# Segment sums of a graph layer: two buckets' matmuls alternate between the column halves of TensorE

## The chip, the cores and the metric

The kernel runs on one core of a Trainium2 chip. The metric is the device time of one execution, in microseconds. Engines are named PE (TensorE; PEld is its weight loads), DVE (VectorE), ACT (ScalarE), POOL (GpSimd) and SP (SyncE). Each engine works through its own program in order and waits on semaphores for the others.

## What is computed

A graph layer on 3,125 nodes of 256 features with 53,125 edges, and behind it a feed-forward layer with 8 experts. What matters here is the first part: per edge a product of the projected node row, a radial row and a factor, and the sums of these over the edges of each node, in 1 + 3 + 5 planes.

```python
_x = x @ W_down + b_down
l0_pair = _x[j] * rbf_r * factor_r
agg0 = segment_sum(l0_pair, i, num_segments=N)
agg1 = segment_sum(l0_pair[:, None, :] * sph_v1, i, num_segments=N)
aggh = segment_sum(l0_pair[:, None, :] * sph_v0, i, num_segments=N)
l0_node = _x * agg0 @ W_up0 + b_up0
l1_node = sum(square(_x[:, None, :] * agg1 @ W_up1), axis=1)
lh_node = sum(square(_x[:, None, :] * aggh @ W_uph), axis=1)
node = concatenate([l0_node, l1_node, lh_node], axis=-1)
h = silu(layernorm(node @ W_n1 + b_n1, ln_g, ln_b))
x = x + h @ W_n2 + b_n2 + x_normed
H = gelu(layernorm(x) @ W1 + b1); probs = softmax(H @ Wg + bg)
out = x + probs[best] * (H @ Wd[best] + bd[best])
```

## The kernel before

**Stages.** Up to about 690 us the edges are projected, multiplied and scattered to DRAM, sorted by node: 98 buckets of 32 nodes, each with 5 slots of 128 edges. From there to about 1245 us the buckets are summed while the node network runs beside them. The rest sorts the nodes by expert and runs the experts.

**A bucket.** `load_bucket` (SP) loads its edges into one of 8 ring buffers. `hot` (DVE, L1171 to L1179) makes the one-hot matrix of its local node numbers (`oh5`, L1173) and multiplies it by the 9 factors of each edge into `ohs` (L1177), in one of two buffers. `sums` (PE, L789 to L797) multiplies, for each of the 5 slots, the 64 features of the edges (the stationary operand, 64 columns wide) by `ohs` (288 columns), and accumulates. Each float32 matmul stands as two records in the trace, so a bucket is ten. The result of an even bucket goes to partitions 0 to 63 of `ps[0]`, that of an odd one to 64 to 127, which is also the half of the array's columns that it uses. `take_sums` (ACT, L614 to L618) copies that half to `agg`.

**A step.** Four buckets are a tile of 128 nodes. `stages` (L309) writes the order of each engine's program: for each of the four buckets of a step first the engine's bucket function, then the stage functions given for that place, each for a tile some steps back (its lag). On PE (`fused`, L863):

```python
stages(pe, sums, (((1, up(0)), (3, turn_x), (4, gate)), ((1, up(1)), (2, turn_h)),
                  ((1, n1), (2, n2)), ((3, lift(0)), (3, lift(1)))),
```

ACT's program has `squares(0)` and `turned_x` behind the first take, `squares(1)` and `turned_h` behind the second, nothing behind the third, two `gelu` and `silu` behind the fourth. DVE's bucket function is `next_hot`, the hot of the *next* bucket; behind the first stands `pairx`, behind the second `norms(0)` and `take_g`, behind the third `norms(1)`, behind the fourth `norm`.

**Who waits for whom in a tile.** `pairx` (L1191) wants all four takes of the tile and makes `nx`. `up` (L806) multiplies `nx`, first half then second half, both into `ps[1]` and `ps[2]`, so `up(1)` waits until `squares(0)` (ACT, L625 to L628) has read them. `norms` (DVE, L1199) reduces the squares. `n1` (L817) wants both norms. `norm` (L1205 to L1248) is a chain of small operations: it adds the bias to n1's result (L1211), adds n2's to the rows (L1216), normalises both, and hands on to `silu` and `turn_x`. `lift` (L838) and `gate` (L860) are the feed-forward's first layer and its gate.

Of the kernel before, what the change touches and what calls it, by code (L numbers as in the profile page):

```python
# [19 lines left out]
N, D, P, E = 3125, 256, 64, 53125  # L20
HID, NE = 1024, 8
S3, S5 = 3, 5
PLANES = 1 + S3 + S5
LN_EPS = 1e-5
L = 128
# [3 lines left out]
W = 32  # L29
# [3 lines left out]
SLOTS = 5  # L33
# [24 lines left out]
RING = 8  # L58
# [4 lines left out]
BW = PLANES * W  # L63


def gnn_moe(nc, x, src, dst, sph_b, sph_a, rbf, fac, w_down, b_down, w_up0, b_up0, w_up1, w_uph,
            w_n1, b_n1, ln_g, ln_b, w_n2, b_n2, w1, b1, wg, bg, wd, bd, out):
    ctx = ExitStack()
    with ctx:
        def sb(name, shape, dt=F32):  # L70
            return ctx.enter_context(nc.sbuf_tensor(name, shape, dt))

        def sem(name):
            return ctx.enter_context(nc.semaphore(name))
# [10 lines left out]
        arena = sb("arena", [L, 20920])  # L85
        work = sb("work", [L, WORK])
        agg = arena[:, 0:(PAIRS + 1) * BW].rearrange("p (q s w) -> p q s w", s=PLANES, w=W)
        at = (PAIRS + 1) * BW
        ring = []
# [3 lines left out]
        oh5 = []  # L93
        for n in range(2):
            oh5.append(arena[:, at:at + SLOTS * W].rearrange("p (s w) -> p s w", w=W))
            at += SLOTS * W
        assert at <= 20920


        at = 0  # L100
# [19 lines left out]
        at = 0  # L120

        def take(n):
            nonlocal at
            at += n
            return work[:, at - n:at]
# [22 lines left out]
        at = 0  # L148
# [10 lines left out]
        at_ohs = at  # L159
        assert at_ohs >= at_rec  # L160
        ohs = [take(SLOTS * BW).rearrange("p (s k w) -> p s k w", k=PLANES, w=W) for _ in range(2)]
        lg = take(NT * NE).rearrange("p (t e) -> p t e", e=NE)
        assert at <= WORK

        at = at_ohs
# [4 lines left out]
        at = 0  # L170
# [12 lines left out]
        at = (PAIRS + 1) * BW  # L183
# [65 lines left out]
        ps = [ctx.enter_context(nc.psum_tensor(f"bank{n}", [L, 512], F32)) for n in range(8)]  # L249
# [11 lines left out]
        s = {n: sem(n) for n in names}  # L261
# [6 lines left out]
        ld_ring = [sem(f"ld_ring{n}") for n in range(RING)]  # L268
# [437 lines left out]
        def _(pe):  # L706
# [66 lines left out]
            for bank, a in ((5, srcf_h), (6, near_h)):  # L773
                for t in range(HT):
                    done = nc.tensor.transpose(ps[bank][:, t * HALVES:(t + 1) * HALVES], a[:, t * L:(t + 1) * L], ident[0:HALVES, 0:HALVES])
# [11 lines left out]


            def sums(i, j):  # L789
                o, b = j % 2, i * RING + j  # L790
                pe.wait_ge(ld_ring[j], 16 * i + 16)
                pe.wait_ge(s["ohs_ready"], b + 1 + 2)
                pe.wait_ge(s["agg_sb"], b + 1)
                for c in range(SLOTS):
                    done = nc.tensor.matmul(ps[0][o * P:(o + 1) * P, 0:BW], ring[j][:, c, 0:P],  # L795
                                            ohs[o][:, c, :, :].rearrange("p k w -> p (k w)"), start=(c == 0), stop=(c == SLOTS - 1))
                done.then_inc(s["agg_ps"], 1)  # L797


            def up(h):  # L800
# [62 lines left out]
            def fused():  # L863
                stages(pe, sums, (((1, up(0)), (3, turn_x), (4, gate)), ((1, up(1)), (2, turn_h)),
                                  ((1, n1), (2, n2)), ((3, lift(0)), (3, lift(1)))),

                       [(n1, NT - 2), (n2, NT - 3), (up(0), NT - 1), (up(1), NT - 1), (lift(0), NT - 4), (lift(1), NT - 4),
                        (lambda t, par: n1(t, par, gates=4), NT - 1), (turn_x, NT - 3), (lambda t, par: gate(t, par, ahead=3), NT - 4),
                        (turn_h, NT - 2), (n2, NT - 2), (lift(0), NT - 3), (lift(1), NT - 3),
                        (turn_x, NT - 2), (gate, NT - 3), (turn_h, NT - 1), (n2, NT - 1), (lift(0), NT - 2), (lift(1), NT - 2),  # L870
                        (turn_x, NT - 1), (gate, NT - 2), (lift(0), NT - 1), (lift(1), NT - 1), (gate, NT - 1)])
# [9 lines left out]
            def apart():  # L881
                buckets(pe, sums)
                with pe.Fori(0, TILES) as c:
                    with pe.Fori(0, PAIRS) as q:
                        spill_sums(c, q)

                def tile(t, par):
                    up(0)(t, par)
                    up(1)(t, par)
                    n1(t, par, gates=1)  # L890
                    turn_h(t, par)
                    n2(t, par)
                    turn_x(t, par)
                    lift(0)(t, par)
                    lift(1)(t, par)
                    gate(t, par, ahead=0)

                tiles(pe, NT, tile)
# [52 lines left out]
        def _(dve):  # L951
# [124 lines left out]
            def one_hots(n, par, q):  # L1076
                cols = bass.ds(n * CHUNK + q * GRP, GRP)
                lo = GRP + par * CHUNK + q * GRP

                def put(at_):  # L1080
                    return dve.tensor_tensor(onehot[:, at_:at_ + GRP, :], keyb[:, cols].unsqueeze(2).broadcast_to([L, GRP, NK]),
                                             keys[:, :].unsqueeze(1).broadcast_to([L, GRP, NK]), ALU.is_equal)

                if par and q == CHUNK // GRP - 1:
                    put(0)
                return put(lo)
# [65 lines left out]
            for q in range(CHUNK // GRP):  # L1152
                done = one_hots(0, 0, q)
# [15 lines left out]
            def hot(i, j):  # L1169
                o, b = j % 2, i * RING + j  # L1170
                dve.wait_ge(s["ohs_ready"], b + 1)  # L1171
                dve.wait_ge(ld_ring[j], 16 * i + 16)
                dve.tensor_tensor(oh5[o], ring[j][:, :, R_LOC:R_LOC + 1].broadcast_to([L, SLOTS, W]),  # L1173
                                  iota_w[:, :].unsqueeze(1).broadcast_to([L, SLOTS, W]), ALU.is_equal).then_inc(s["oh_w"], 1)
                dve.wait_ge(s["oh_w"], b + 1)
                dve.wait_ge(s["agg_ps"], b + RING - 1)
                dve.tensor_tensor(ohs[o], oh5[o].unsqueeze(2).broadcast_to([L, SLOTS, PLANES, W]),  # L1177
                                  ring[j][:, :, R_FAC:R_FAC + PLANES].unsqueeze(3).broadcast_to([L, SLOTS, PLANES, W]),
                                  ALU.mult).then_inc(s["ohs_ready"], 1)  # L1179


            def next_hot(i, j):
                if not isinstance(i, int) or i * RING + j + 1 < NB:
                    hot(i + (j + 1) // RING, (j + 1) % RING)
# [117 lines left out]
            def apart():  # L1302
# [12 lines left out]
                tiles(dve, NT, tile)  # L1315

            hot(0, 0)
            choose(dve, fused, apart)
            dve.wait_ge(s["g_read"], NT + 3)
# [134 lines left out]
```

## Time and profile before

| | us |
|---|---|
| median of 3 runs | 1555.41 (1552.67 to 1555.71) |
| profiled execution, its own time | 1553.01 |
| its span | 1551.3 |
| PE busy in the span | 1160.8 (75%) |
| DVE busy in the span | 747.2 (48%) |
| ACT busy in the span | 348.1 (22%) |
| matmuls of L795 (sums), busy | 280.3 |
| DVE L1177 (hot), busy | 162.5 |

The span is the time from the first to the last instruction that the profiler saw; the run's own time is a little longer. Busy shares are averages over stages with different limits, so they are read for one stage at a time. A matmul's end is modelled, so blocks overlap by some hundredths of a microsecond; the distance from start to start is the better measure. The clock granted to PE is a share of 2.4 GHz: it is either whole or half (1.2 GHz), and a number between is a mean over time.

### The profile page before, as it was taken

What the parts mean: (1) busy time and instruction counts of PE and PEld (TensorE: products, weight loads), DVE (VectorE), ACT (ScalarE), POOL (GpSimd) and SP (SyncE); (2) the same over time, 40 slices, a digit from 0 to 9 for tenths busy, and PEclk for the clock granted to TensorE, in tenths of its full rate; (3) what the DMA queues carried; (4) which work ended last, traced back from release to release, by engine and by line L of the source; (5) the groups of instructions that cost most, each with busy time, mean ns of one, the idle gap of its engine ahead of it and who ended that gap; (6) DMA issues with size and microseconds to landing.
All of it is one profiled execution on the core that took longest, in us unless ns stands there. A gap on an engine that the chain in (4) does not pass through costs nothing.

```text
span 1551.3 us, 21155 instructions
## 1 busy us (share of the span) xinstructions
PE 1160.8 (75%) x6056; PEld 837.5 (54%) x6057; DVE 747.2 (48%) x1773; ACT 348.1 (22%) x998; POOL 475.3 (31%) x486
## 2 busy tenths in 40 slices
PE   0067567686578686118899999999999970899997
PEld 0045345354355454105566666666666660799986
DVE  3255455444545544317676676667666531011111
ACT  0010000000000000002343443344344440344432
POOL 0007777777777777820000000000000006011111
PEclk9997865556855655559899999999999975899999
DMA  9833433344433334992111111111110344111210
GB/s 331 312 82 111 120 114 96 102 119 119 117 112 96 107 116 118 153 164 50 31 40 30 33 34 34 34 34 34 34 32 18 100 145 170 58 48 46 61 48 25
DMA packets 152714, 140.68 MB, mean 91 GB/s; under 512 B 99645, under 2 KB 133523, under 8 KB 149213
## 3 DMA queue, kind: packets, MB, share of 16 engines
q1 hardware_dynamic: 116503, 83.97, 19.4%
q10 hardware_dynamic: 19462, 30.61, 7.4%
q0 software_dynamic: 16704, 25.54, 5.0%
q8 instruction: 23, 0.38, 0.1%
q14 instruction: 22, 0.18, 0.0%
HBM read 86.27 MB, written 54.43 MB: 91 GB/s over the span
## 4 chain that ended last, share of the span: by engine, by line
PE 48%; issue 22%; POOL 16%; DVE 7%; DMA 3%; another core or an unknown queue 2%; ACT 1%; DVEq 1%; POOLq 1%; SPq 0%; ACTq 0%
POOL sorted_edges L494 16%; PE bank L795 14%; PE bank L838 11%; PE bank L930 6%; PE bank L806 4%; PE bank L860 3%; PE bank L817 2%; PE bank L713 2%; PE bank L831 2%; PE bank L749 1%; PE bank L762 1%; DMA sorted_edges<-work,posi 1%; DVE st L1041 1%; DMA arena<-in_src 1%
## 5 line engine op out<-in xcount | busy, mean ns | idle before, releaser
L494 POOL DMA_INDIRECT sorted_edges<-work,posi x416 | 421.0, 1012 | 245.8 <-issue 245.1
L795 PE MATMUL bank<-work,arena 128*64 128x288 f32 x980 | 280.3, 441 | 52.0 <-DVE work L1177 51.8
L795 PEld LDWEIGHTS bank<-work,arena 128*64 128x64 f32 x980 | 135.1, 147 | 165.8 <-issue 91.5
L838 PEld LDWEIGHTS bank<-work,w_sb 128*128 128x128 f32 x1728 | 206.2, 197 | 17.2 <-issue 11.9
L518 POOL DMA_INDIRECT sorted_tokens<-recs,work x25 | 24.0, 958 | 622.9 <-DVE work L1395 615.6
L838 PE MATMUL bank<-work,w_sb 128*128 128x128 f32 x1728 | 210.9, 282 | 4.8 <-ACT work L685 2.9
L1177 DVE TENSOR_TENSOR work<-arena 128x1440 f32<-128x1440 f32 x98 | 162.5, 1658 | 90.1 <-PE bank L795 86.2
L749 PE MATMUL bank<-arena,uppb 128*128 128x396 bf16 x104 | 50.8, 488 | 156.5 <-DVE work L1097 146.5
L762 PE MATMUL bank<-arena 128*128 128x64 f32 x832 | 152.1, 368 | 0.0
L647 ACT ACTIVATE work<-bank,b1c 128x128 f32<-128x128 f32 x432 | 119.3, 379 | 140.5 <-PE bank L838 140.4
L762 PEld LDWEIGHTS bank<-arena 128*128 128x128 f32 x832 | 148.4, 280 | 2.6 <-issue 0.4
L749 PEld LDWEIGHTS bank<-arena,uppb 128*128 128x128 bf16 x104 | 13.8, 132 | 208.2 <-DVE work L1097 197.9
L749 PE MATMUL bank<-arena,onesb 128*128 128x396 bf16 x312 | 115.0, 501 | 0.0
L617 ACT ACTIVATE arena<-bank 64x288 f32 (+1 forms) x98 | 39.4, 402 | 325.5 <-PE bank L795 325.4
L1130 DVE TENSOR_SCALAR arena<-arena,lane 128x1024 f32<-128x1024 f32 x52 | 37.9, 770 | 146.2 <-DMA arena<-near_rows 108.4
L930 PE MATMUL bank<-arena,work 128*128 x464 | 104.8, 379 | 0.0
L1097 DVE TENSOR_TENSOR work<-bank,arena 128x396 f32<-128x396 f32 x104 | 59.4, 571 | 73.5 <-PE bank L749 70.3
L575 ACT ACTIVATE recs<-bank 128x256 f32<-128x256 f32 x25 | 9.6, 385 | 377.9 <-PE bank L721 360.7
L1415 DVE TENSOR_TENSOR work<-bank,arena 128x256 f32<-128x256 f32 x29 | 12.3, 425 | 170.2 <-PE bank L930 170.2
L930 PEld LDWEIGHTS bank<-arena,work 128*128 128x128 f32 x464 | 86.0, 190 | 10.5
L523 POOL DMA_INDIRECT out_x<-work,oix x29 | 28.2, 973 | 198.3 <-DVE work L1417 183.7
L806 PE MATMUL bank<-work,wup 64*128 64x64 f32 (+2 forms) x300 | 70.2, 369 | 11.8 <-DVE work L1191 10.8
(172 smaller groups left out, 1264.4 us busy)
## 6 DMA issues: line engine op xcount, KB each, us to landing
arena<-near_rows SPq DMA_DIRECT2D x26, 1024.0 KB, 7.1
sorted_edges<-arena ACTq DMA_DIRECT2D x1, 18130.0 KB, 58.1
arena<-sorted_edges SPq DMA_DIRECT2D x98, 185.0 KB, 2.4
work<-in_edge_attr SPq DMA_DIRECT2D x51, 256.0 KB
sorted_tokens<-zeros_m ACTq DMA_DIRECT2D x1, 8481.0 KB, 60.5
arena<-in_L_ffn_Wd SPq DMA_DIRECT2D x8, 1024.0 KB, 12.1
work<-sorted_tokens SPq DMA_DIRECT2D x29, 257.0 KB, 2.7
sorted_edges<-work,posi POOLq DMA_INDIRECT x416
```

The source lines that it names most:

```text
L494: gp.indirect_dma_start(out=srt[:, :], out_offset=bass.IndirectOffsetOnAxis(ap=posi[par][:, c:c + 1], axis=0), in_=rec[par][:, c, :], in_o ...
L617: act.activation(agg[rows, bass.ds(i * (RING // 2) + j // 2, 1), :, :].rearrange("p q s w -> p (q s w)"), ps[0][rows, 0:BW], ACT.Copy).the ...
L647: done = act.activation(out_[:, lo + m, :], ps[bank][:, m * L:(m + 1) * L], ACT.Gelu, bias=b1c[:, lo + m:lo + m + 1])
L749: done = nc.tensor.matmul(rank, m[:, :], onehot[:, lo:lo + GRP, :].rearrange("p t k -> p (t k)"), start=False, stop=True, skip_group_check ...
L762: done = nc.tensor.matmul(ps[5 + h][:, t * P:(t + 1) * P], pick[par][:, lo:lo + L], span[par][:, h, :], start=True, stop=True)
L795: done = nc.tensor.matmul(ps[0][o * P:(o + 1) * P, 0:BW], ring[j][:, c, 0:P], ohs[o][:, c, :, :].rearrange("p k w -> p (k w)"), start=(c = ...
L806: done = nc.tensor.matmul(ps[bank][:, 2 * W * lo:2 * W * (lo + n_)], wup[rows, k, :], nx[par][rows, 2 * W * a:2 * W * (a + n_)], start=Tru ...
L838: done = nc.tensor.matmul(out_[:, m * L:(m + 1) * L], w1_sb[:, k, (lo + m) * L:(lo + m + 1) * L], a[:, k, :], start=(k == 0), stop=(k == 1))
L860: done = nc.tensor.matmul(ps[3][:, 0:NE], hh[:, m, :], wgs[:, m, :], start=(m == 0), stop=(m == HID // L - 1))
L930: done = nc.tensor.matmul(ps[6 + par][:, 0:D], hh2[par][:, m, :], wd_sb[:, bass.ds(ex * (HID // L * D) + m * D, D)], start=(m == 0), stop= ...
L1097: dve.tensor_tensor(prod[:, cols, :], ps[0][:, 0:GRP * NK].rearrange("p (t k) -> p t k", k=NK), onehot[:, GRP + par * CHUNK + q * GRP:GRP ...
L1177: dve.tensor_tensor(ohs[o], oh5[o].unsqueeze(2).broadcast_to([L, SLOTS, PLANES, W]), ring[j][:, :, R_FAC:R_FAC + PLANES].unsqueeze(3).broa ...
```

## The change

`sums` of an even bucket does nothing. `sums` of an odd bucket waits for the loads and the one-hot products of both buckets and for the take of the bucket before the pair, and then issues the ten matmuls slot by slot, the even bucket's and the odd one's in turn. `agg_ps` is raised behind the last matmul of each. `ohs` has four buffers, two more in a free part of `arena`; a hot waits for the sums of four buckets back instead of two.

```diff
+        ohs_b = []
+        for n in range(2):
+            ohs_b.append(arena[:, at:at + SLOTS * BW].rearrange("p (s k w) -> p s k w", k=PLANES, w=W))
+            at += SLOTS * BW
...
+        ohs = ohs + ohs_b
...
             def sums(i, j):
-                o, b = j % 2, i * RING + j
+                if j % 2 == 0:
+                    return
+                b = i * RING + j
+                pe.wait_ge(ld_ring[j - 1], 16 * i + 16)
                 pe.wait_ge(ld_ring[j], 16 * i + 16)
                 pe.wait_ge(s["ohs_ready"], b + 1 + 2)
                 pe.wait_ge(s["agg_sb"], b + 1)
                 for c in range(SLOTS):
-                    done = nc.tensor.matmul(ps[0][o * P:(o + 1) * P, 0:BW], ring[j][:, c, 0:P],
-                                            ohs[o][:, c, :, :].rearrange("p k w -> p (k w)"), start=(c == 0), stop=(c == SLOTS - 1))
-                done.then_inc(s["agg_ps"], 1)
+                    for o in range(2):
+                        done = nc.tensor.matmul(ps[0][o * P:(o + 1) * P, 0:BW], ring[j - 1 + o][:, c, 0:P],
+                                                ohs[(j - 1 + o) % 4][:, c, :, :].rearrange("p k w -> p (k w)"),
+                                                start=(c == 0), stop=(c == SLOTS - 1))
+                        if c == SLOTS - 1:
+                            done.then_inc(s["agg_ps"], 1)
...
-                dve.wait_ge(s["agg_ps"], b + RING - 1)
-                dve.tensor_tensor(ohs[o], oh5[o].unsqueeze(2).broadcast_to([L, SLOTS, PLANES, W]),
+                dve.wait_ge(s["agg_ps"], b + RING - 3)
+                dve.tensor_tensor(ohs[j % 4], oh5[o].unsqueeze(2).broadcast_to([L, SLOTS, PLANES, W]),
```

How PE's program moves, at the start of a step in the loop. Before (L795 is sums, L806 up, L713 a turn, L860 gate), the first bucket's five matmuls stand ahead of up:

```order
L792 ISA [waits ld_ring0]
L793 REGISTER_ALU [waits ohs_ready]
L795 MATMUL bank0<-work,arena 64x288 [waits agg_sb]
L795 MATMUL bank0<-work,arena 64x288 x4
L802 REGISTER_ALU
L803 ISA [waits nx_ready]
L806 MATMUL bank1<-work,wup 128x64 [waits up_sb]
L806 MATMUL bank1<-work,wup 128x192
L806 MATMUL bank2<-work,wup 128x320
L843 REGISTER_ALU
L713 MATMUL bank5<-ident,work 128x128 [waits th_sb,xf_ready]
```

Changed (all lines are some lines further down: L804 is sums, L817 up, L718 a turn, L871 gate), from turn_x to the second up:

```order
L718 MATMUL bank5<-ident,work 128x128 [waits th_sb,xf_ready]
L718 MATMUL bank5<-ident,work 128x128
L867 ISA
L871 MATMUL bank3<-wgs,work 128x8 [waits g_read,n1_read,h_sb]
L871 MATMUL bank3<-wgs,work 128x8 x7
L798 ISA
L800 ISA [waits ld_ring1,ld_ring0]
L801 REGISTER_ALU [waits ohs_ready]
L804 MATMUL bank0<-work,arena 64x288 [waits agg_sb]
L804 MATMUL bank0<-work,arena 64x288 x9
L814 REGISTER_ALU [waits nx_ready]
L817 MATMUL bank1<-work,wup 128x64 [waits up_sb]
```

The even bucket's matmuls have moved behind up, turn_x and gate, into one block of ten with the odd bucket's.

Further down in the same step of PE's program, between turn_h and lift, before (L817 is n1, L831 n2):

```order
L713 MATMUL bank5<-ident,work 128x128
L792 REGISTER_ALU [waits ld_ring2]
L795 MATMUL bank0<-work,arena 64x288 [waits agg_sb,ohs_ready]
L795 MATMUL bank0<-work,arena 64x288 x4
L817 MATMUL bank3<-wn1,work 128x256 [waits g_read,n1_read,red_sb]
L817 MATMUL bank3<-wn1,work 128x256 x2
L831 MATMUL bank4<-wn2,work 128x256 [waits y_read,th_sb]
L831 MATMUL bank4<-wn2,work 128x256
L792 REGISTER_ALU [waits ld_ring3]
L795 MATMUL bank0<-work,arena 64x288 [waits agg_sb,ohs_ready]
```

and changed (L828 is n1, L842 n2):

```order
L718 MATMUL bank5<-ident,work 128x128
L828 MATMUL bank3<-wn1,work 128x256 [waits g_read,n1_read,red_sb]
L828 MATMUL bank3<-wn1,work 128x256 x2
L842 MATMUL bank4<-wn2,work 128x256 [waits y_read,th_sb]
L842 MATMUL bank4<-wn2,work 128x256
L800 REGISTER_ALU [waits ld_ring3,ld_ring2]
L804 MATMUL bank0<-arena 64x288 [waits agg_sb,ohs_ready]
L804 MATMUL bank0<-arena 64x288 x9
```

No sums stand between turn_h and n1 any more. The programs of ACT and SP keep their order; that of DVE too, with the other buffers written.

## Rows read from the trace of the kernel before

**Rows 1.** busy time by engine in the stretch of the sums (the windows view)
```profile
core 0: us, PE busy (x) PEld busy (x) DVE busy (x) ACT busy (x) POOL busy (x), PEclk, DMA share, GB/s
713.50:1228.40 514.90, 503.12 (x2512) 332.18 (x2511) 354.64 (x817) 198.79 (x509) 0.00 (x0) 0.94 0.12 31
```

**Rows 2.** timeline of PE: the first and last n1 of 23 steps (start us, us, what)
```profile
713.52 1.56 PE L817 MATMUL bank<-wn,work 128*128 128x256 f32 x6
...
1228.39 1.56 PE L817 MATMUL bank<-wn,work 128*128 128x256 f32 x6 [1.59 <-DVE work L1199]
```

**Rows 3.** timeline of PE in one step; the numbers are start us and length us
```profile
970.89 1.35 PE L806 MATMUL bank<-work,wup 64*128 64x64 f32 x6
972.17 0.44 PE L713 MATMUL bank<-ident,work 128*128 128x128 f32 x2
972.44 1.85 PE L860 MATMUL bank<-wgs,work 128*128 128x8 f32 x16
974.22 2.64 PE L795 MATMUL bank<-work,arena 128*64 128x288 f32 x10
976.79 1.35 PE L806 MATMUL bank<-work,wup 64*128 64x64 f32 x6
...
981.01 1.56 PE L817 MATMUL bank<-wn,work 128*128 128x256 f32 x6
...
985.93 3.84 PE L838 MATMUL bank<-work,w_sb 128*128 128x128 f32 x32
```

**Rows 4.** timeline of DVE: the same step, and two rows of another
```profile
917.43 0.42 DVE L1216 TENSOR_TENSOR recs<-recs,bank 128x256 f32 x1 [0.49 <-PE bank L831]
...
923.04 0.33 DVE L1173 TENSOR_TENSOR arena<-arena,iota_w 128x160 f32<-128x160 f32 x1 [0.19 <-DVE recs L1248]
...
974.47 0.17 DVE L1260 TENSOR_TENSOR work<-bank,bgr 128x8 f32 x1 [0.32 <-PE bank L860]
...
979.07 0.98 DVE L1199 TENSOR_REDUCE work<-work 128x64 f32<-128x192 f32 x2 [0.52 <-ACT work L628]
979.97 0.32 DVE L1173 TENSOR_TENSOR arena<-arena,iota_w 128x160 f32<-128x160 f32 x1
...
983.60 0.42 DVE L1216 TENSOR_TENSOR recs<-recs,bank 128x256 f32 x1 [0.49 <-PE bank L831]
...
989.69 0.33 DVE L1173 TENSOR_TENSOR arena<-arena,iota_w 128x160 f32<-128x160 f32 x1 [0.65 <-DVE recs L1248]
...
991.71 0.75 DVE L1191 TENSOR_TENSOR work<-arena,xT 128x576 f32 x1
```

**Rows 5.** timeline of PE where sums of both halves meet; last, one block alone
```profile
715.02 4.15 PE L795 MATMUL bank<-work,arena 128*64 128x288 f32 x20
...
715.31 1.38 PE L795 MATMUL bank<-work,arena 128*64 128x288 f32 x5
...
716.53 1.19 PE L795 MATMUL bank<-work,arena 128*64 128x288 f32 x7
...
978.44 2.64 PE L795 MATMUL bank<-work,arena 128*64 128x288 f32 x10
```

**Rows 6.** timeline of ACT in the same step
```profile
971.49 0.42 ACT L635 ACTIVATE work<-work 128x256 f32<-128x256 f32 x1
971.81 0.39 ACT L617 ACTIVATE arena<-bank 64x288 f32 x1
...
976.99 0.41 ACT L617 ACTIVATE arena<-bank 64x288 f32 x1 [3.58 <-PE bank L795]
978.18 0.31 ACT L625 ACTIVATE work<-bank,bup 128x64 f32<-128x64 f32 x1 [0.78 <-PE bank L806]
```

**Rows 7.** timeline of PE after idle time, and after a gate
```profile
744.74 2.50 PE L806 MATMUL bank<-work,wup 64*128 64x64 f32 x6 [4.14 <-DVE work L1191]
...
747.17 0.69 PE L713 MATMUL bank<-ident,work 128*128 128x128 f32 x2
...
951.15 4.33 PE L795 MATMUL bank<-work,arena 128*64 128x288 f32 x10
```


## Prediction

> **What bounds the kernel now.** I read the busy time by stretches first [rows 1]. From 713.5 to 1228.4 us, the stretch in which the sums run beside the node network, PE is busy 503.1 of 514.9 us, DVE 354.6 and ACT 198.8. So a reader sees PE full there, and the first guess is that any PE time taken out comes back as time. The first and the last n1 of this stretch [rows 2] lie 1228.39 - 713.52 = 514.87 us apart, with 23 steps of four buckets between their starts: 22.4 us a step. That is the yardstick below. The granted clock of 0.94 [rows 1] says that about 12% of the stretch ran at 1.2 GHz; 12% of 22.4 is 2.7 us a step, which cost half of itself, 1.3 us.
>
> Then the timeline of PE in one undisturbed step [rows 3]. Read it as a list of blocks: up (first half) at 970.89, turn_x, gate, sums at 974.22, up (second half), turn_h, [sums], n1 at 981.01, n2, [sums], lift from 985.93. A block of sums takes from 974.22 to 976.79, 2.57 us, and there are four of them. From 970.89 to the end of lift, 985.93 + 3.84 = 989.77, is 18.9 us, and with the fourth block 21.4 (ends overlap a little): the work of a step with nothing waited for, of which the sums are 10.3. It is they that keep PE at work while ACT and DVE prepare what up, n1 and n2 want. DVE does wait in this step, but for PE; its own work with its own short gaps is about 17.0 us: four hots of 2.02 (989.69 to 991.71), pairx 0.75, two norms of 0.90 (979.07 to 979.97), take_g 0.17, one add of 0.33, and 5.85 from L1216 to the next hot, the mean of 5.61 and 6.09, since every other step crosses the edge of the loop [rows 4].
>
> **What the change does, part by part.**
>
> *Half-array blocks that run together.* A pair of blocks now alternates between the two halves. The trace of before has a place where the two halves meet with nothing between: 20 matmuls in 4.15 us, against 2.64 for ten alone, so 4.15 instead of 5.28 [rows 5]. The windows inside show how: 5 matmuls in flight over 1.38 us while one bucket runs alone, 7 over 1.19 us after the second has begun. Both halves really stream at once, at no loss to either. With matmuls of both halves in turn there is no reason for the overlap to end, so a pair should take about what one block takes: 2.64 at best, 4.15 at worst by that row. I take 2.64. The Trainium skill, "TensorE: Matmul & The Clock Gate" (section "Part 3: Packing small matmuls", what overlaps and what doesn't), says that a weight load overlaps matmuls in flight only when the row group differs, which is a rule against this change, since both halves use all rows; "TensorEngine Tiling (Array Packing)" (section "Key Properties") says that tiles load and multiply in parallel. By the first the pair would stay at 5.2 us, by the second it would be near 2.6. The row speaks for the second.
>
> PE's work of a step falls by 2 x 2.57 = 5.1 us, to 16.3. So PE stops being the bound, and the question is what is.
>
> *The order.* The first pair of a step is issued where sums of its odd bucket stood: behind up, turn_x and gate, not ahead of them. ACT's order is not touched: take_sums of the even bucket, then the squares of up's first half. That take now waits for the pair, so the squares do too, though up was done long before. Behind these squares stand up's second half on PE and the norms on DVE; behind DVE's first norms (in-order) stand take_g, the third hot, the second norms, and only then n1. Likewise n1 no longer has a block of sums ahead of it that hides the second norms. The chain closes on itself through DVE:
>
> - hot of the odd bucket 2.02, pairx to up 0.80 (0.75 and the hand-over) [rows 4]
> - up, turn_x, gate: 970.89 to 974.22, 3.33 [rows 3]
> - the pair until ACT's take starts: 974.22 to 976.99, 2.77 [rows 3, 6]
> - take 0.32 (an ACT instruction of 0.42 and the next start 0.32 apart), squares until the norms start, 978.18 to 979.07, 0.89 [rows 4, 6]
> - norms 0.90, take_g 0.17, hot 2.02 [rows 4]
> - second norms 0.98 and 0.05 of hand-over to n1, then n1 and n2 until DVE's L1216: 981.01 to 983.60, 2.59, so 3.62. The fourth hot (0.90 + 2.02, and the add 0.33, 3.25 in all) lies beside it [rows 3, 4]
> - L1216 to the next step's hot, 5.85 [rows 4]
>
> Sum: 2.02 + 0.80 + 3.33 + 2.77 + 0.32 + 0.89 + 0.90 + 0.17 + 2.02 + 3.62 + 5.85 = 22.7 us. With every matmul at 2.4 GHz the new step is 0.3 us *longer* than today's mean of 22.4. The whole 5.1 us of PE time has become waiting: about 1.3 us behind the pair for the squares, about 2.5 us ahead of n1, and the rest ahead of up.
>
> *The four buffers.* They let a hot run up to three buckets ahead, and remove the waits of L1177 for PE. These are idle time of an engine that was not the bound, and in the new step the place of each hot in DVE's order decides, so this gives nothing by itself; with two of them the second pair's hots would have had to wait for the first pair. The later landing of the ring's loads costs nothing: a slot is asked for when its pair is done, with eight slots for about 50 us of work.
>
> *The clock.* This is the term that decides the size. Before, where PE waited 4.14 us for pairx, the following up ran at 1.2 GHz, 2.50 us instead of 1.35, and the turn behind it 0.69 instead of 0.44; and behind up, turn_x and gate, which use little of the array, the block of sums often took 4.33 instead of 2.64 [rows 7]. The new step has such a stretch twice: idle PE, then up, turn_x, gate, and later idle, up, turn_h, idle. What it leads into, up and the pair, n1 and n2, is on the chain. At 1.2 GHz throughout, the pair costs 1.7 more, up and turn_x 1.4 more (1.15 and 0.25). n1 and n2 are not seen at 1.2 GHz before; their lower bound is no loss, the upper is the ratio of up's rows, 2.50 / 1.35 = 1.85 on some 2.4 us: 2.0 more. Together up to 5.1. I take the pair's 1.7 whole (it follows gate, and the idle time is now longer), n1 and n2 at 1.2 and up with turn_x at 0.4, since a full stretch (n1, n2, pair, lift) comes ahead of the latter: 3.3. The step is 26.0 us.
>
> **The sum.** 26.0 - 22.4 = 3.6 us more in each of 23 steps: +83 us. The first step, where hots bound, and the tail of the loop I cost at nothing: each holds one or two pairs, and what a pair saves there the two takes behind it, now in a row, take back; if not, it is 2 to 3 us. All before 690 us and after 1245 us is untouched. Profiled execution: 1553.0 + 83 = 1636; the median of the runs is 2.4 higher, so 1638 us. Differences under 0.2% (3 us) can't be told from none.
>
> **The rivals.**
> 1. *Same chain, clock as now.* 22.7 to 24.0 us a step (none or all of today's 1.3 us on the chain): +7 to +37 us, 1562 to 1592. For it: a pair might use the array fully enough to lift the clock at once. Against it: the idle gaps. 0.11.
> 2. *The halves don't run together*, so the change doesn't do what it says. The pair then costs 2.57 more on the chain, 25.3, and 1.7 at 1.2 GHz as before, 27.0: +106 us, 1661. The weight-load rule of "TensorE: Matmul & The Clock Gate" in the Trainium skill, named above, would give this time too. For it: the row of 4.15 us shows only some 1.1 us of overlap. Against it: 7 matmuls in flight [rows 5]. 0.07.
> 3. *Faster.* PE's 5.1 us do come back, and DVE's own work is the next bound. Place: ACT's take ahead of the squares. If something I don't see frees the squares of the pair (the pair ready a step early), the chain breaks and DVE's 17.0 us stand: 23 x 5.4 = 124 us off, 1431. It decides from the point where the chain is under 22.4, so all my terms would have to be 0.3 us too large in sum and the clock not fall at all. For it: PE was 98% busy. Against it: ACT's order in the program is fixed, and pairx needs the previous step's last take, so PE can't run ahead. 0.04.
>
> **How the numbers follow.** Forecast 0.76, rivals 0.11, 0.07 and 0.04; 0.02 is for a chain that comes out even with today's. Predicted 1638, the likeliest case. Its own terms run from 23.3 us (the pair's clock at a third) to 27.8 (all at 1.2 GHz), 1576 to 1680. The range that leaves out 2 in 10 is 1570 to 1674: it takes in the upper part of rival 1 and all of rival 2. Faster by over 0.2%: 0.04; within: 0.02; slower: 0.94.
>
> **What would show it.** PE busy in the stretch of the sums falls from 98% to 80 or 85%, and the granted clock there to about 0.8; two buckets' 20 matmuls stand as one block of 2.7 us (4.4 at 1.2 GHz); ACT's squares L625 start about 0.3 us behind the start of the take, itself behind the pair; PE idles ahead of the second up for ACT, ahead of n1 for DVE's L1199 and ahead of the first up for pairx; DVE's waits for the sums at L1177 are gone, and a longer one ahead of the first norms stands in their place. Wrong would be: a step under 22.4 us, no wait of PE behind the pair, or a pair block of over 5 us.

## The result, and the profile after

The changed kernel takes 1679.13 us (median of 4, 1674.62 to 1682.53) against 1555.56 for the kernel before (median of 4): a ratio of 1.080, interval 1.077 to 1.083. That is 123.6 us slower. The direction was forecast and the size was not: 1638 had been predicted, and 1679 lies 5 us above the range.

The page of the changed kernel: its span, the engines' busy time, and the granted clock in 40 slices.

```profile
span 1676.5 us, 21101 instructions
...
PE 1133.9 (68%) x6056; PEld 838.5 (50%) x6057; DVE 744.2 (44%) x1773; ACT 346.6 (21%) x998; POOL 475.3 (28%) x486
...
PEclk9997576676676555577878777777787776699999
```

Over the slices 18 to 32 (some 42 us each), where the sums run, the clock reads 7 or 8 tenths; in the kernel before its mean over the stretch of the sums was 0.94. The stretch of the 23 steps, now from 720 to 1350.9 us, in the windows view (to be read against [rows 1]):

```profile
core 0: us, PE busy (x) PEld busy (x) DVE busy (x) ACT busy (x) POOL busy (x), PEclk, DMA share, GB/s
720.00:1350.90 630.90, 492.84 (x2520) 345.21 (x2520) 351.55 (x818) 197.67 (x509) 0.00 (x0) 0.77 0.09 25
```

PE is busy 78% of it (forecast: 80 to 85%), where it had been 98%, and its granted clock fell from 0.94 to 0.77. The matmuls' PE time even fell a little, from 503.1 to 492.8 us, and the stretch is 116 us longer. It is the picture of an engine that has stopped being the bound.

The timeline of PE at the start, with the first n1, and the last n1 of the 23 steps, which answer to [rows 2]. Both views end inside the n1, so they show five of its six records:

```profile
699.02 5.07 PE L804 MATMUL bank<-work,arena 128*64 128x288 f32 x20 [57.34 <-DVE work L1188]
705.07 2.65 PE L804 MATMUL bank<-arena 128*64 128x288 f32 x20 [0.97 <-ACT arena L622]
...
720.05 2.50 PE L828 MATMUL bank<-wn,work 128*128 128x256 f32 x5 [2.41 <-DVE work L1210]
...
1350.91 2.50 PE L828 MATMUL bank<-wn,work 128*128 128x256 f32 x5 [1.59 <-DVE work L1210]
```

1350.91 - 720.05 = 630.9 us over 23 steps is 27.4 us a step, against 22.4: 5.0 more, 116 of the 125.2 us by which the span grew. 6.5 us lie ahead of the first n1 (2.3 of these because the first bucket's load landed later in this execution) and the rest, 2.6 us, behind the last.

One step in PE's timeline, to be read against [rows 3]:

```profile
1003.52 1.40 PE L817 MATMUL bank<-work,wup 64*128 64x64 f32 x6 [2.75 <-DVE work L1202]
1004.85 0.69 PE L718 MATMUL bank<-ident,work 128*128 128x128 f32 x2
1005.33 3.42 PE L871 MATMUL bank<-wgs,work 128*128 128x8 f32 x16
1008.68 4.02 PE L804 MATMUL bank<-work,arena 128*64 128x288 f32 x20
1014.03 1.35 PE L817 MATMUL bank<-work,wup 64*128 64x64 f32 x6 [1.33 <-ACT work L633]
...
1018.03 2.66 PE L828 MATMUL bank<-wn,work 128*128 128x256 f32 x6 [2.28 <-DVE work L1210]
1020.48 1.66 PE L842 MATMUL bank<-wn,work 128*128 128x256 f32 x4
1022.07 2.65 PE L804 MATMUL bank<-arena 128*64 128x288 f32 x20
1024.64 3.84 PE L849 MATMUL bank<-work,w_sb 128*128 128x128 f32 x32
```

- 1008.68: both buckets' 20 records in 4.02 us, most of it at half clock. 1022.07: the same 20 in 2.65, which is what one bucket's ten took before [rows 5]. The halves do run at once, all the way.
- 1014.03 and 1018.03: the waits in brackets are new. PE waits 1.33 us for ACT's squares and 2.28 us for DVE's second norms.
- 1005.33: the gate, 3.42 us instead of 1.85. It runs at half clock from end to end.

Over the 23 steps PE idles 6.0 us a step (0.4 before): 3.8 ahead of the two ups and 2.2 ahead of n1.

The same step on ACT and DVE, to be read against [rows 4, 6]:

```profile
1012.84 0.40 ACT L622 ACTIVATE arena<-bank 64x288 f32 x1 [9.17 <-PE bank L804]
...
1013.15 0.30 ACT L630 ACTIVATE work<-bank,bup 128x64 f32<-128x64 f32 x1
...
1014.01 0.99 DVE L1210 TENSOR_REDUCE work<-work 128x64 f32<-128x192 f32 x2 [8.62 <-ACT work L633]
...
1017.01 0.96 DVE L1210 TENSOR_REDUCE work<-work 128x64 f32<-128x192 f32 x2
...
1022.30 0.42 DVE L1227 TENSOR_TENSOR recs<-recs,bank 128x256 f32 x1 [1.15 <-PE bank L842]
...
1027.75 0.33 DVE L1184 TENSOR_TENSOR arena<-arena,iota_w 128x160 f32<-128x160 f32 x1
...
1029.78 0.75 DVE L1202 TENSOR_TENSOR work<-arena,xT 128x576 f32 x1
...
1030.66 1.35 PE L817 MATMUL bank<-work,wup 64*128 64x64 f32 x6 [2.18 <-DVE work L1202]
```

The take at 1012.84 had waited 9.17 us for the pair, and stands ahead of the squares (1013.15); the first norms (1014.01) follow the squares, having waited 8.62 us. L1227 (L1216 of before) has waited for n2. From the first up at 1003.52 the chain returns to the first up at 1030.66.

### The profile page after: what moved, and what is told of

Same layout as the page of the kernel before. It is cut to its first block, busy times and chain, and to the rows that moved or that the text cites. A ratio compares the mean times of both kernels' runs of the same rounds, so it can differ in the third digit from the quotient of the medians.

```text
span 1676.5 us, 21101 instructions
## 1 busy us (share of the span) xinstructions
PE 1133.9 (68%) x6056; PEld 838.5 (50%) x6057; DVE 744.2 (44%) x1773; ACT 346.6 (21%) x998; POOL 475.3 (28%) x486
## 4 chain that ended last, share of the span: by engine, by line
PE 36%; issue 26%; POOL 16%; DVE 14%; DMA 2%; another core or an unknown queue 2%; ACT 2%; DVEq 1%; POOLq 1%; SPq 0%; ACTq 0%
POOL sorted_edges L499 16%; PE bank L849 7%; PE bank L804 7%; PE bank L941 6%; PE bank L871 4%; PE bank L828 4%; PE bank L842 2%; PE bank L817 2%; DVE work L1210 2%; PE bank L718 1%; DVE work L1202 1%; DVE arena L1184 1%; DMA sorted_edges<-work,posi 1%; DVE a L1037 1%
## 5 line engine op out<-in xcount | busy, mean ns | idle before, releaser
L804 PE MATMUL bank<-work,arena 128*64 128x288 f32 x500 | 113.1, 630 | 57.3 <-DVE work L1188 57.3
L767 PE MATMUL bank<-arena 128*128 128x64 f32 x832 | 145.5, 357 | 0.0
L767 PEld LDWEIGHTS bank<-arena 128*128 128x128 f32 x832 | 142.1, 269 | 2.5 <-issue 0.5
L1210 DVE TENSOR_REDUCE work<-work 128x64 f32<-128x192 f32 x100 | 48.7, 530 | 206.3 <-ACT work L633 206.3
L817 PE MATMUL bank<-work,wup 64*128 64x64 f32 (+2 forms) x300 | 71.1, 372 | 92.5 <-DVE work L1202 59.7
L828 PE MATMUL bank<-wn,work 128*128 128x256 f32 x150 | 68.7, 627 | 52.0 <-DVE work L1210 52.0
L804 PEld LDWEIGHTS bank<-work,arena 128*64 128x64 f32 x500 | 52.1, 213 | 103.3 <-issue 100.3
L817 PEld LDWEIGHTS bank<-work,wup 64*128 64x128 f32 x300 | 43.5, 192 | 114.8 <-issue 59.4
```

Of the source, the lines that this page charges most:

```text
L767: done = nc.tensor.matmul(ps[5 + h][:, t * P:(t + 1) * P], pick[par][:, lo:lo + L], span[par][:, h, :], start=True, stop=True)
L817: done = nc.tensor.matmul(ps[bank][:, 2 * W * lo:2 * W * (lo + n_)], wup[rows, k, :], nx[par][rows, 2 * W * a:2 * W * (a + n_)], start=Tru ...
L828: done = nc.tensor.matmul(ps[3][:, 0:D], node[par][:, k, :, :, :].rearrange("p q h w -> p (q h w)"), wn1[:, k, :], start=(k == 0), stop=(k ...
L1210: done = dve.tensor_reduce(node[par][:, k, :, h, :], sq[par][:, h, a:a + n_, :].rearrange("p s (q w) -> p q w s", q=2), AX.X, ALU.add)
```

## The experiments

All are edits of the changed kernel, each timed beside the kernel before. The step is the distance of the first and the 24th n1 in each run's trace, over 23; the clock is the granted clock from 720 to 1200 us (the steps of e7 and e8 end at 1181 and 1188 us; over them alone it is 0.83 and 0.87). The step is the better yardstick for two runs: no edit touches what stands ahead of the first hot, and yet that hot starts anywhere between 682 and 694 us in these traces, so some 10 us of a difference in time can be that alone.

| run | time, us | ratio to before (interval) | step, us | clock |
|---|---|---|---|---|
| before | 1550.8 to 1555.6 | 1 | 22.4 | 0.94 |
| changed | 1679.1 | 1.080 (1.077 to 1.083) | 27.4 | 0.76 |
| e1_buffers | 1553.4 | 1.001 (0.999 to 1.004) | 22.3 | 0.95 |
| e2_serial | 1602.6 | 1.036 (1.030 to 1.042) | 24.6 | 0.88 |
| e3_act_pair | 1612.2 | 1.039 (1.036 to 1.043) | 24.8 | 0.80 |
| e4_warm | 1584.7 | 1.022 (1.017 to 1.026) | 23.9 | 0.92 |
| e5_early | 1564.7 | 1.008 (1.003 to 1.012) | 22.8 | 0.79 |
| e6_early_serial | 1566.4 | 1.010 (1.005 to 1.016) | 22.7 | 0.86 |
| e7_mid | 1503.7 | 0.970 (0.965 to 0.974) | 20.2 | 0.83 |
| e8_mid_warm | 1515.3 | 0.975 (0.968 to 0.982) | 20.5 | 0.86 |
| e9_serial_warm | 1596.5 | 1.028 (1.022 to 1.034) | 24.1 | 0.96 |
| e10_mid_serial | 1581.5 | 1.019 (1.014 to 1.023) | 23.5 | 0.86 |

### The buffers alone

The changed kernel with the sums of before put back, so that four buffers and the looser wait of the hots (`b + RING - 3`) are all that is left. Against the kernel before, the sums differ in the buffer they read:

```diff
-                                            ohs[o][:, c, :, :].rearrange("p k w -> p (k w)"), start=(c == 0), stop=(c == SLOTS - 1))
+                                            ohs[j % 4][:, c, :, :].rearrange("p k w -> p (k w)"), start=(c == 0), stop=(c == SLOTS - 1))
```

> Four buffers for the one-hot products and hots that may run three buckets ahead, but each bucket's sums where they stood before. My theory (the new order of the pair makes a longer chain, and the half clock stretches it): same as before, 1550 to 1558 us, with DVE's waits for the sums at the product gone and nothing gained, since PE still bounds. Rival (the buffers themselves cost, by where they lie or by what the earlier hots collide with): slower by a good part of the 124 us.

No difference that can be measured. In its trace the product never waits for the sums (86.2 us of such waits before). DVE's idle time stands ahead of the norms instead, 98.0 us where it was 34.0, and the step is the same: the waits were idle time of an engine that didn't bound. Where the buffers lie costs nothing either.

### The pair without alternating

```diff
-                for c in range(SLOTS):
-                    for o in range(2):
+                for o in range(2):
+                    for c in range(SLOTS):
```

> The changed kernel with the pair in one block, but the even bucket's ten records first and the odd bucket's behind them instead of slot by slot in turn. Theory (the halves really run at once when alternated): the block grows from 2.65 to 4.2 to 4.6 us at 2.4 GHz and from 4.0 to 6 to 8 at 1.2 GHz; on the chain that is 1.5 to 3 us for each of 23 steps, 1710 to 1750 us. Rival (alternating gives nothing): within 10 us of 1679.

Neither came: it is 77 us *faster* than the changed kernel, not slower. 65 of these us lie in the 23 steps, 2.8 each; its first n1 came 9.6 us earlier, which is most of the rest. PE's timeline in one step, from the gate to the second up:

```profile
1044.88 1.86 PE L871 MATMUL bank<-wgs,work 128*128 128x8 f32 x16
1046.67 4.15 PE L804 MATMUL bank<-work,arena 128*64 128x288 f32 x20
1050.75 1.35 PE L817 MATMUL bank<-work,wup 64*128 64x64 f32 x6
```

The block is longer, 4.15 us, as expected. But the second up follows it with no wait. The even bucket's ten records end 2.6 us after the start either way, and its take and the squares now run beside the odd bucket's. So I had charged to the chain what is not on it: only the even half is. Where the alternated pair leaves PE idle for 1.33 us, this one keeps it at work, and the gate at 1044.88 ran at full clock, 1.86. That explains why it isn't slower.

That it is 2.8 us a step faster is the clock (0.88 instead of 0.76), as the links of the chain show. These are means over the 20 full steps in which a gate runs, in us from start to start (e4 comes below):

| link | forecast, full clock | forecast | changed | e2 | e4 |
|---|---|---|---|---|---|
| first up to the pair | 3.33 | 3.73 | 4.97 | 3.63 | 3.54 |
| pair to the first squares | 3.09 | 4.79 | 4.97 | 4.20 | 4.57 |
| squares to the first norms | 0.89 | 0.89 | 0.86 | 0.86 | 0.86 |
| first norms to the second | 3.09 | 3.09 | 2.98 | 2.98 | 2.98 |
| second norms to L1227 | 3.62 | 4.82 | 5.55 | 4.63 | 3.62 |
| L1227 to the next first up | 8.67 | 8.67 | 8.60 | 8.60 | 8.62 |
| sum | 22.69 | 26.0 | 27.9 | 24.9 | 24.2 |

All that e2 gains is in the three links that hold PE's work. At full clock the link from the pair to the squares is 3.09 us in e2 (step at 1046.67) and in alternated pairs (several steps of e4) alike, so the order of the matmuls in the pair costs or saves nothing on the chain by itself. Why a longer block goes with a higher clock is seen only so far: PE idles 3.0 us a step here and 6.0 in the changed kernel.

### ACT takes both behind the squares

```diff
             def take_sums(i, j):
-                rows = slice(j % 2 * P, (j % 2 + 1) * P)
+                if j % 2 == 0:
+                    return
+                for k in (j - 1, j):
+                    rows = slice(k % 2 * P, (k % 2 + 1) * P)
```

(and k for j in the rest of it)

> The changed kernel, but ACT takes both buckets behind the squares of the first up instead of waiting with the first take in front of them. Theory: the first squares no longer wait for the pair, DVE's first norms, take_g and third hot run beside the gate and the pair, and about 2 us leave the chain of each step (27.1 to 25.1 by the rows of the changed kernel's step): about 1630 us, down to 1590 if the clock falls less often. Rival (what costs is the clock or the pair alone, not ACT's order): 1665 or more.

67 us off, 60 of them in the steps: 2.6 us a step, somewhat more than the 2 of the expectation, at nearly the same low clock (0.80). The order of ACT's program, which the change left as it was, is about half of the loss.

### The clock held up by idle matmuls

```diff
+            def fill(n, bank):
+                def run(t, par):
+                    for _ in range(n):
+                        nc.tensor.matmul(ps[bank][:, 0:D], onesf[:, :], w1_sb[:, 0, 0:D], start=True, stop=True)
+                return run
...
-                stages(pe, sums, (((1, up(0)), (3, turn_x), (4, gate)), ((1, up(1)), (2, turn_h)),
-                                  ((1, n1), (2, n2)), ((3, lift(0)), (3, lift(1)))),
+                stages(pe, sums, (((1, up(0)), (3, turn_x), (4, gate)), ((1, fill(3, 6)), (1, up(1)), (2, turn_h)),
+                                  ((1, fill(5, 6)), (1, n1), (2, n2)), ((3, lift(0)), (3, lift(1)), (3, fill(5, 2)))),
```

> The changed kernel with idle matmuls (ones by a weight, into PSUM banks that nobody reads then) where PE waits: 3 ahead of the second up, 5 ahead of n1, 5 behind lift, each 0.43 us at 2.4 GHz, so about as long as the idle time there. They compute nothing that is used. Theory (the half clock is what takes the step from 22.7 to 27.4 us): the clock stays up but behind the gate, the step falls to 22.9 to 24.0, 1565 to 1600 us. Rival (the longer step is made of waits and not of the clock): 1679 or, for the added work, slower.

Thirteen idle matmuls, 6.0 us of PE's time a step (137.7 us on L877 in all), made the kernel 94 us faster, 81 of them in the steps: 27.4 to 23.9 us a step, inside the theory's range. Nothing in the program's order or waits was taken away, so this is the clearest sign that time went through the clock. In PE's timeline L877 are the idle matmuls:

```profile
1040.02 1.56 PE L877 MATMUL bank<-w_sb,onesf 128*128 128x256 f32 x6
1041.51 1.35 PE L817 MATMUL bank<-work,wup 64*128 64x64 f32 x6
1042.80 0.44 PE L718 MATMUL bank<-ident,work 128*128 128x128 f32 x2
1043.07 2.32 PE L877 MATMUL bank<-w_sb,onesf 128*128 128x256 f32 x10
1045.42 1.56 PE L828 MATMUL bank<-wn,work 128*128 128x256 f32 x6
```

n1 at 1045.42 now takes 1.56 instead of 2.66. What is left above 22.7 is almost all from a fall behind the gate: the pair there took 3.9 to 5.1 us instead of 2.65 in 16 of 21 steps. In the kernel before the block there was slow in 12 of 21, in the changed kernel the pair is in all 21.

### Both pairs at the even places

Sums of an even bucket do the pair, those of an odd one nothing; takes likewise, and hots are two buckets ahead:

```diff
             def sums(i, j):
-                if j % 2 == 0:
+                if j % 2:
                     return
...
-                if not isinstance(i, int) or i * RING + j + 1 < NB:
-                    hot(i + (j + 1) // RING, (j + 1) % RING)
+                if not isinstance(i, int) or i * RING + j + 2 < NB:
+                    hot(i + (j + 2) // RING, (j + 2) % RING)
...
             hot(0, 0)
+            hot(0, 1)
```

> Alternated pairs issued at the even places (ahead of the first up, and ahead of n1, where single blocks stood before), with hots two buckets ahead and both takes there. Theory (place, not pairing, made the long chain): the first up's squares wait for nothing, the chain is hot, pairx, the PE row from up through gate, second up and turn to the end of the second pair (7.7 us), n1 to L1216 2.6, and 5.85: 18.9 us at 2.4 GHz. The stretch up to turn_h uses little of the array, so the clock falls there and adds 2 to 3: 21 to 22, 1525 to 1550 us. Rival (a paired block costs by lowering the clock wherever it stands): 24 us a step and more, 1590 or more.

1564.7 us: 114 us less than the changed kernel, and still not under the one before; 1525 to 1550 had been expected. Pairs, takes and hots have all moved, so this shows that the order explains most of the loss, and not which part of it; e3 alone had 2.6 of the 4.6 us a step. The clock took more than the 2 to 3 us expected: the second up takes 2.46 us in the mean where 1.35 is full clock, the gate 3.1 instead of 1.85, and the pair ahead of n1 4.5 instead of 2.65. The same with the halves one after the other:

> The same early places, but the ten records of the even bucket first and the odd one's behind, so the halves meet only once in a pair. Theory: PE bounds again with 21 to 22 us of work, 22 us a step, 1535 to 1560 us, at a granted clock of about 0.9; against e5 it shows what alternating is worth where nothing else waits. If the lost clock eats all that alternating saves, e5 and this are equal within 10 us, as e2 against the changed kernel suggests it may.

Equal to e5 within 2 us, some 6 us above the expected 1560, with the clock at 0.86 instead of 0.79 and 1.4 us of idle PE a step instead of 2.8: here too PE's time that alternating saves comes back as a lower clock and idle time.

### First pair at the start, second behind n2

```diff
-                if j % 2:
+                if j % 4 in (1, 2):
                     return
+                j -= j % 2
```

(in sums and takes of e5; hots as there)

> First pair at the start of the step as in e5, second pair behind n1 and n2 as in the changed kernel. Theory: DVE's own chain bounds, n1 starts as soon as the second norms are done: 17.9 us at 2.4 GHz; the low stretch of PE from up to n1 is longer than in e5 by its idle time, so n1 and n2 run at 1.2 GHz and add 2 to 3: 20.5 to 21.5 us, 1510 to 1535 us. If the clock decides more than the chain, it is slower than e5.

1503.7 us, 6 us under the expected range and 3% under the kernel before. The step in PE's timeline:

```profile
1002.05 2.65 PE L809 MATMUL bank<-arena 128*64 128x288 f32 x20
1004.62 3.84 PE L854 MATMUL bank<-work,w_sb 128*128 128x128 f32 x32
1008.39 2.65 PE L809 MATMUL bank<-work,arena 128*64 128x288 f32 x20
1011.27 1.35 PE L822 MATMUL bank<-work,wup 64*128 64x64 f32 x6 [0.23 <-DVE work L1207]
1012.54 0.44 PE L722 MATMUL bank<-ident,work 128*128 128x128 f32 x2
1012.82 1.85 PE L876 MATMUL bank<-wgs,work 128*128 128x8 f32 x16
1014.60 1.44 PE L822 MATMUL bank<-work,wup 64*128 64x64 f32 x6
...
1018.08 2.93 PE L833 MATMUL bank<-wn,work 128*128 128x256 f32 x6 [1.43 <-DVE work L1215]
1020.80 1.90 PE L847 MATMUL bank<-wn,work 128*128 128x256 f32 x4
```

Both pairs take 2.65 us, here and, within a few hundredths, in every step. The first (1008.39) is done before pairx lets up start; n1 waits for the norms and for nothing else, though it runs at half clock (2.93 us). So by the waits DVE's chain bounds it, with n1 and n2 at half clock on it. No run tests this alone, and what the clock still costs here stays open (e8).

> e7 with idle matmuls, one ahead of the second up and three ahead of n1 (0.43 us each at 2.4 GHz; nothing uses them). Theory: the clock stays up over n1 and n2, 19 to 20 us a step, 1475 to 1500 us. Rival (PE has no idle time there to fill): equal to e7 or slower.

No gain (the rival), 12 us slower. n1 and n2 did come back to nearly full clock (2.8 us a step for both, 4.7 in e7), but the idle matmuls take 3.3 us of PE's time a step, and the second up behind one of them takes 2.0 us in the mean instead of 1.4. From the third on the steps range from 18.4 to 22.4 us, so the idle matmuls help in some and are in the way in others.

### Two runs on what alternating is worth

> e2 (pair not alternated) with the idle matmuls of e4 ahead of n1 (5) and behind lift (5); none ahead of the second up, where PE doesn't wait in e2. Question: why e2 was 77 us faster than the changed kernel. Theory now: on the chain only the even bucket's ten records count, which end at the same time either way, and the longer block merely keeps PE busy where it would have waited, so the whole difference is the clock. Then, with the clock held up in both, e9 and e4 are equal within 0.4 us a step: 23.5 to 24.3 us, 1575 to 1595 us. Rival (alternating itself slows the pair or holds the take back): e9 stays well under e4, at 1545 or less.

e9 comes to 24.1 us a step and e4 to 23.9, in the theory's range (its time, 1596.5 us, is 1.5 above). With the clock held up in both, the 2.8 us between e2 and the changed kernel are gone. But they are not a pure pair. e9 has its own fillers, and its link from L1227 to the next up is 9.8 us against 8.6 in e4, while its pair-to-squares link is 3.7 against 4.6; the two nearly cancel. The links in e2's table are the stronger evidence that the difference was the clock's.

> e7 (first pair at the step's start, second behind n2) with the halves one after the other. Theory: here PE's time is needed, 21.4 us of work in a step of 20.2, so what alternating saves counts: PE bounds again, 21.8 to 22.5 us a step, 1540 to 1560 us, at a granted clock of 0.9 or more, against 1504 for e7. Rival (the better clock pays for the longer block, as it did in e2): within 10 us of e7, and then the gain of e7 is the order's alone.

It is 78 us slower than e7, 23.5 us a step, more than expected (1540 to 1560), at a clock of 0.86 and not 0.9. Inside the loop PE waits ahead of neither up: it bounds again, as the theory had it. But it still waits 1.8 us a step ahead of n1, and n1 and n2 run at half clock (2.93 and 1.91 us), which the theory had left out. In this order alternating is worth 3.2 us a step. The same edit that lost 2.8 us a step in the changed kernel gains 3.2 here.

## Why the prediction was right in direction and short in size

- *The halves run at once*: right. 20 records take 2.65 us at full clock, what ten took. This decides between the two pages of the Trainium skill: "TensorEngine Tiling (Array Packing)" (section "Key Properties") has it right here, and the rule in "TensorE: Matmul & The Clock Gate" of the Trainium skill (section "Part 3: Packing small matmuls"), that a weight load overlaps matmuls in flight only when the row group differs, does not hold for these two halves, which share all rows. At half clock from end to end a pair takes 5.07 us, also with both halves at once; the prediction's sign of being wrong, a block of over 5 us, would have misled there.
- *PE stops being the bound and its time turns into waits*: right, by the waits at the second up (1.33 us forecast as 1.3) and at n1 (2.28 against 2.5), and shown by e3 and e7, which change only the order of the programs and gain 2.6 and 7.2 us a step.
- *The buffers give nothing*: right, e1.
- *The clock decides the size*: right as a mechanism (e4), too small as a sum: 3.3 us forecast, 4.9 in the step at 1003.52, 5.45 in the mean of the table under e2 (1.64 + 1.88 + 1.93). Term by term in the step at 1003.52: from up to the pair 1008.68 - 1003.52 = 5.16 us against 3.33 at full clock, 1.8 more where I had put 0.4. **This is the step that failed**: I priced up and the turn at half clock and left the gate out, which the row of before had at 1.85 us and which grew by 1.6. I had called it work that uses little of the array, as a cause of the fall, and forgot that it suffers from it. up itself, for which I had up to 1.15 us, hardly slowed: both ups of a step take 2.85 us in the mean, 2.82 before.
- From the pair to the squares, 4.47 us against 3.09: 1.4 more, forecast 1.7 (1.9 in the mean). From the second norms to L1227, 1017.01 to 1022.30: 5.29 against 3.62, 1.7 more (1.9 in the mean), forecast 1.2; I had taken a part of the 2.0 where nearly all of it came. The return from L1227 to up is 8.36 against 8.67 forecast.
- Together: 22.69 + 1.83 + 1.38 + 1.67 - 0.31 - 0.12 = 27.14 (the last for the links from the squares to the second norms), which is this step, first up to first up; the mean of all 23 is 27.4, with the first two, which the chain does not yet fill, at 20.9 and 24.6. The forecast of 26.0 is short by 1.4, and 23 x 1.4 = 32 of the 41 us missed. The rest is the first step and the tail, which I had costed at nothing: the pair there starts when both hots are done, at half clock, 5.07 us for the first at 699.02. 2.3 us of it are the later landing of a load.
- *The all-cold bound*, 27.8 us, lay almost where the result is, but by luck: it was no bound. It left out the gate's 1.6 us. It took 4.33 us [rows 7] for a block at 1.2 GHz throughout; in the trace its first eight records lie 0.48 us apart and the last two 0.32 and 0.24: the clock rose inside it. A pair at half clock from end to end takes 5.07 (699.02), 2.4 more than 2.65 and not 1.7. With both, all at half clock is an estimated 22.7 + 2.4 + 1.4 + 1.6 + 2.0 = 30.1 us. Single steps of the trace take up to 29.5. The 2.3 us left out are about what did not come: up's 1.15 us and parts of the other terms.
- *The range* should have reached up to that bound: the idle stretches were sure, and only their price was open. Rival 2 was costed too low in the same way: it kept only the pair's 1.7 us of the forecast's own 3.3 for the clock. With all of it the step is 28.6 us, and the time some 1698.

## What to carry to other kernels

Freeing the bounding engine moves the bound to the longest chain through the others: follow the chain around a whole step in the new order before counting the saving, and ask of each in-order engine what now stands behind the wait. Put a grouped block where nobody on that chain waits behind it. The pairs of e5 stand where single blocks had covered someone's latency, one of them ahead of n1, and that only equals the kernel before; e7 has the first done before pairx lets up start and the second behind n2, and it gains 3%. e7 and the changed kernel hold nearly the same instructions and differ by 175 us. And where PE becomes idle, the upper bound prices everything on the chain at half clock, small operations too, each by a block that ran at half clock from its first record to its last.

## What was not expected of the hardware

That the kernel could be faster with the pair's halves one after the other than at once, though the block itself is longer: e2 against the changed kernel, 77 us, with the clock at 0.88 against 0.76. That 6.0 us of useless matmuls a step pay for themselves, e4, 94 us. And the gate: its 16 records of 8 columns take 3.42 us instead of 1.85 at half clock. Their weight loads stand one behind the other, 3.53 us for the 16 at 1005.12 against 1.86 in the kernel before, so loads are slowed as much as streaming is.
